# State scan of a four-layer kernel: the next batch's steps one state later, B and C rows by two transfers each

## The edit

- **Rows by two transfers.** Each row goes as a half with B and a half with C (128x512 each). The half with B waits for DVE's B products of four states before (`dbu_set`), the half with C for POOL's product of four states before (`hc_set`) and, since both count on one semaphore, for the landing of its own half with B. In SP's queue C of state n-1 stands behind B of state n. DVE waits for B alone, POOL for both.
- **The store** of a batch's `bc` stands behind the half with B of state 12 of the batch before, no longer at the batch's own start.
- **One state later:** the gate product (j = 1 to 2) and `row_stats` (5 to 6) on DVE; `take_xnT`, `activate`, `take_low`, `soft_parts`, `take_back`, `take_rows` and `apply_norm` on ACT; `project_low` and `project_dt` on PE (`project_z` one earlier); `inverse_std` on POOL. Of the step size ACT's exponential and two additions move from `soft_parts` to state 9, ahead of the logarithm, and POOL's first piece from state 8 to 9.
- **The eight gathers** on POOL in the scan, four in batch 0 (j = 4 to 7) and four in batch 1 (j = 0 to 3), all stand in batch 0 (j = 4, 5, 6, 7, 8, 10, 14, 15). ACT's `scale_fetched` for them stands at state 4 of batch 1 instead of 5.

```
+        STORE_AT = 12
+        FETCH_AT = (4, 5, 6, 7, 8, 10, 14, 15)
...
+            def spread_c(n):
+                k = n % 4
+                sp.wait_ge(bc_loaded[k], 32 * (n // 4) + 16)
+                if n >= 4:
+                    sp.wait_ge(hc_set, n - 3)
+                sp.dma_start(bc_all[k][:, S:2 * S], bc_rows[n:n + 1, S:2 * S].to_broadcast([P, S])).then_inc(bc_loaded[k], 16)
...
             def spread_rows(b):
-                if b:
-                    store_rows(b)
-                else:
+                if b == 0:
...
                     if n >= 4:
-                        sp.wait_ge(hc_set, n - 3)
-                    sp.dma_start(bc_all[j % 4], bc_rows[n:n + 1, :].to_broadcast([P, 2 * S])).then_inc(bc_loaded[j % 4], 16)
+                        sp.wait_ge(dbu_set, EH * (n - 3))
+                    sp.dma_start(bc_all[j % 4][:, 0:S], bc_rows[n:n + 1, 0:S].to_broadcast([P, S])).then_inc(bc_loaded[j % 4], 16)
+                    if j == STORE_AT and b < NB - 1:
+                        store_rows(b + 1)
+                    if j > 0:
+                        spread_c(n - 1)
+                spread_c(n)
...
                 if x > 0:
-                    act.wait_ge(act_step, steps.n)
-                    steps.link(A(u2, u1, ACT.Exp, scale=-1.0))
                     for h in range(EH):
                         last = A(delta[x % 2][:, h, :], bank(LOOSE[h]), ACT.Relu)
                     last.then_inc(relu_set, 1)
-                    steps.link(A(u1, u2, ACT.Identity, bias=1.0))
-                    A(u3, u1, ACT.Copy, bias=-1.0).then_inc(soft_one, 1)
+
+            def soft_rest(x):
+                act.wait_ge(act_step, steps.n)
+                steps.link(A(u2, u1, ACT.Exp, scale=-1.0))
+                steps.link(A(u1, u2, ACT.Identity, bias=1.0))
+                A(u3, u1, ACT.Copy, bias=-1.0).then_inc(soft_one, 1)
...
-                        if after and j == 1:
+                        if after and j == 2:
                             gate_sum(b - 1)
...
-                    if b == 0 and 4 <= j < 8:
-                        fetch(3 * QT + (j - 4) // 2, j % 2)
-                    if b == 1 and j < 4:
-                        fetch(3 * QT + 2 + j // 2, j % 2)
-                    if j in (8, 10, 11, 12) and b < NB - 1:
+                    if b == 0 and j in FETCH_AT:
+                        fetch(3 * QT + FETCH_AT.index(j) // 2, FETCH_AT.index(j) % 2)
+                    if j in (9, 10, 11, 12) and b < NB - 1:
                         next(size)
```

More of the change, by code:

```diff
@@ L1017, in states @@
                         convolve(b + 1, j - 4)
-                    if before and j == 6:
+                    if before and j == 7:
                         project_low(b + 1)
-                    if before and j == 7:
+                    if before and j == 8:
                         project_dt(b + 1)
-                    if before and j in (10, 11):
-                        project_z(b + 1, j - 10)
+                    if before and j in (9, 10):
+                        project_z(b + 1, j - 9)
                     if after and j == 13:
@@ L1398, in states @@
                         scale_rows(b + 1)
-                    if before and j == 1:
+                    if before and j == 2:
                         take_xnT(b + 1)
@@ L1409, in states @@
                         late_apply(b + 2)
-                    if before and j == 5:
+                    if before and j == 6:
                         activate(b + 1)
                         act.preload_act_table_set(LN_EXP)
-                    if before and j == 6:
+                    if before and j == 7:
                         take_low(b + 1)
-                    if before and j == 7:
+                    if before and j == 8:
                         soft_parts(b + 1)
                     if before and j == 9:
+                        soft_rest(b + 1)
                         soft_log(b + 1)
-                    if after and j == 3:
+                    if after and j == 4:
                         take_back(b - 1)
-                    if after and j == 4:
+                    if after and j == 5:
                         take_rows(b - 1)
-                    if after and j == 10:
+                    if after and j == (11 if before else 10):
                         apply_norm(b - 1)
@@ L1964, in state @@
             def state(n, j, between):
-                dve.wait_ge(bc_loaded[j % 4], 16 * (n // 4 + 1))
+                dve.wait_ge(bc_loaded[j % 4], 32 * (n // 4) + 16)
                 if n >= NS and j == 0:
@@ L1987, in between @@
                             added_stats(b + 2)
-                        if after and j == 1:
+                        if after and j == 2:
                             gate_sum(b - 1)
-                        if after and j == 5:
+                        if after and j == 6:
                             row_stats(b - 1)
@@ L2120, in states @@
                                     bc_all[j % 4][:, S:2 * S].unsqueeze(1).to_broadcast([P, own, S]), ALU.mult).then_inc(hc_set, 1)
-                    if j == 5 and b > 0:
+                    if j == 6 and b > 0:
                         inverse_std(1, b - 1)
```

5 lines of the change are left out of this document (3 added, 2 removed).

## The program it belongs to

```
x_act = silu(causal_conv(x_in));  dt_lr, B, C = split(x_act @ W_x)
delta = softplus(dt_lr @ W_dt + b_dt);  A = -exp(A_log)        # 256 channels, 16 states
h[t]  = exp(delta[t] * A) * h[t-1] + (delta[t] * x_act[t]) * B[t]
y[t]  = sum over the 16 states of h[t] * C[t]  + x_act[t] * D
out   = (y * silu(z)) @ W_out
```

## Where the time went without the edit

| | |
|---|---|
| median of 3 runs | 665.01 us (663.41 to 665.39) |
| the profiled execution, its own time | 662.23 us |
| its span, first to last instruction | 660.4 us |
| state scan in it, first B product to last scan | 229.27 to 472.13 us |
| DVE busy over the span | 453.6 us (69%) |
| PE busy / POOL busy / ACT busy | 529.6 / 374.9 / 334.9 us |

### One profiled run, no edit

The page is one execution under the profiler, slowest core; times in us unless marked ns, Lnnn a source line. Parts: engine busy times, 40 slices in busy tenths (PEclk is TensorE's granted clock), DMA queues, the critical chain, the costliest instruction groups (busy, mean ns, idle before and its releaser), DMA issues.

```text
span 660.4 us, 9558 instructions
## 1 busy us (share of the span) xinstructions
PE 529.6 (80%) x3244; PEld 415.0 (63%) x3244; DVE 453.6 (69%) x987; ACT 334.9 (51%) x622; POOL 374.9 (57%) x306
## 2 busy tenths in 40 slices
PE   8988888997959495559546966898787889898994
PEld 5666558996837353447345735543356789898974
DVE  3444682653613799979897999999868554545585
ACT  3444551442413679644984596788150344444444
POOL 1011106455455178997898599789641666566640
PEclk9989998997988887759965995899898999999997
DMA  4234002742121455544225434534100111111213
GB/s 128 76 137 161 30 1 58 254 156 60 49 53 51 126 192 175 171 165 161 106 103 189 140 129 131 176 133 154 48 18 4 41 41 45 41 40 43 73 62 94
DMA packets 33679, 66.29 MB, mean 100 GB/s; under 512 B 6449, under 2 KB 20342, under 8 KB 33120
## 3 DMA queue, kind: packets, MB, share of 16 engines
q1 hardware_dynamic: 27136, 44.31, 20.6%
q0 software_dynamic: 4768, 9.32, 5.6%
q10 hardware_dynamic: 1728, 12.06, 5.1%
HBM read 57.60 MB, written 8.52 MB: 100 GB/s over the span
## 4 chain that ended last, share of the span: by engine, by line
PE 39%; DVE 17%; POOL 15%; issue 13%; ACT 7%; another core or an unknown queue 6%; DMA 2%; POOLq 0%; DVEq 0%; ACTq 0%
POOL w L2119 6%; PE ps L762 5%; PE ps L734 5%; PE ps L770 5%; PE ps L746 4%; PE ps L738 4%; POOL wide L2119 4%; DVE wide L1978 3%; DVE ps L1971 2%; PE ps L828 2%; DVE w L1978 2%; DVE work L1650 1%; DMA w<-bc_rows 1%; POOL work L2081 1%
## 5 line engine op out<-in xcount | busy, mean ns | idle before, releaser
L2207 POOL DMA_INDIRECT rows<-xn_rows,source x78 | 77.0, 987 | 81.2 <-DVE place L1659 24.8
L1978 DVE TENSOR_TENSOR_SCAN wide<-work,ps 128x512 f32<-128x512 f32 x86 | 99.8, 1203 | 0.4 <-ACT work L1356 0.4
L1971 DVE TENSOR_TENSOR ps<-ps,w 128x512 f32<-128x512 f32 x128 | 81.6, 684 | 6.2 <-DMA w<-bc_rows 6.0
L2119 POOL TENSOR_TENSOR wide<-wide,w 128x1024 f32<-128x1024 f32 x22 | 52.0, 2362 | 28.0 <-DVE wide L1978 27.8
L1356 ACT ACTIVATE work<-work,a_neg 128x512 f32<-128x512 f32 x86 | 56.6, 710 | 14.2 <-DVE wide L1978 6.5
L1709 DVE TENSOR_TENSOR wide<-wide,ps 128x512 f32<-128x512 f32 x39 | 26.8, 687 | 51.3 <-PE ps L738 29.1
L926 PE MATMUL ps<-ident,w 128*128 128x128 f32 x192 | 36.7, 354 | 26.4 <-POOL w L2119 26.4
L1699 DVE COPY xT<-ps 128x128 f32<-128x128 f32 x78 | 22.1, 286 | 50.8 <-remote 23.9
L762 PE MATMUL ps<-xT,wide 128*128 128x128 f32 x312 | 44.9, 290 | 10.1 <-DVE xT L1699 8.3
L926 PEld LDWEIGHTS ps<-ident,w 128*128 128x128 f32 x192 | 30.2, 185 | 35.2 <-POOL w L2119 32.3
L926 PE MATMUL ps<-ident,wide 128*128 128x128 f32 x192 | 32.5, 325 | 24.4 <-POOL wide L2119 24.3
(11 more groups left out here) (347 smaller groups left out, 1261.7 us busy)
## 6 DMA issues: line engine op xcount, KB each, us to landing
w<-bc_rows SPq DMA_DIRECT2D x64, 512.0 KB, 3.8
w<-in_w ACTq DMA_DIRECT2D x2, 2304.0 KB, 9.2
wg<-in_wg ACTq DMA_DIRECT2D x1, 2304.0 KB
wu<-in_wu ACTq DMA_DIRECT2D x1, 2304.0 KB
wd<-in_wd ACTq DMA_DIRECT2D x4, 576.0 KB
w<-y_choice SPq DMA_DIRECT2D x8, 256.0 KB, 2.8
y_slots<-yout SPq DMA_DIRECT2D x20, 64.0 KB
rows<-xn_rows,source POOLq DMA_INDIRECT x78
```

Source lines behind the costliest of these rows:

```text
L1971: V.tensor_tensor(dbu[:, h, :], du[:, h, :], bc_all[j % 4][:, 0:S], ALU.mult).then_inc(dbu_set, 1)
L1978: V.tensor_tensor_scan(st[n % 3][:, h, :], dA[n % 3][:, h, :], dbu[:, h, :], 0.0, ALU.mult, ALU.add).then_inc(st_set if h else st_half, 1)
L2119: G.tensor_tensor(hc[j % 4][:, 0:own, :], st[n % 3][:, 0:own, :], bc_all[j % 4][:, S:2 * S].unsqueeze(1).to_broadcast([P, own, S]), ALU.mu ...
L2207: G.indirect_dma_start(out=xin[i % RING][:, :], out_offset=None, in_=xn_rows, in_offset=bass.IndirectOffsetOnAxis(ap=source[:, i:i + 1], a ...
```

## Timing with the edit

Change in run time: -0.9%.

The changed kernel took **659.56 us** (median of 8 runs, 657.39 to 662.65) against 664.73 for the kernel before in the same comparison: ratio **0.991 [0.989, 0.994]**. A second comparison on another chip gave 0.995 [0.990, 0.999]. Forecast were 661.6 and a ratio of 0.995. The profiled execution took 657.73 us with a span of 655.9, 4.5 less than before. Of these, 3.1 lie between the first scan's start and the last one's end.

What follows compares the result with a forecast made beforehand. DVE was taken to set the pace, POOL's lateness causing waits: 3.2 us at state 34 (0.1 lost contained) plus 0.2 at the next boundary gave 3.4 us, so 661.6 us; own range 660 to 663.5, 8 in 10 from 658.0 to 665.2.

Steps and rivals of the forecast that it cites:

- The bound and the ceiling: In the scan, DVE sets the pace; its waits, together 12.7 us, are the most any edit can bring.
- The rows: DVE's 6.0 us of row waits go as DMA waits; a half lands in 3.8 us.
- The gathers: On POOL in batch 0, each costs 1.17 us; three extra end the product of state 15 3.5 us later, at 296.8.
- End of batch 0: Scan of state 18 at 299.75 against 299.65 before: -0.1 us, row waits turning into waits for POOL and PE.
- Batch 1 to state 34: State 23 starts 1.63 us earlier, POOL hardly follows; scan of state 34 at 362.3 instead of 365.55, 3.2 us gained.
- Batch 2 to the end: Batch 2 starts 3.2 us early, the gate product's 0.24 us wait goes; 3.4 us gained in all.
- The part set at nothing: ACT's burst that cost 0.81 us at 391.55, with `apply_norm` next to silu of z: between +0.8 and -1 us.
- After the scan: Nothing is changed behind the scan, so the rest moves as a whole.
- The end of batch 0: Rival: all waits there go too, POOL's extra 3.5 us being hidden; 6.9 us gained, 658.1 us; chance 0.12.
- ACT was not late at state 24: Rival: ACT late in batch 1, 2.8 us waited for, 664.4 us; chance 0.21 together with half rows no earlier.
- Rows that come no earlier: Rival: C's half, waiting for POOL, holds SP's queue; 665 us; chance 0.21 together with ACT late.
- Gathers held up by DVE: Rival: each gather waits for DVE's pair of scans, costing 2.32 us more; 3.6 us slower, 668.6 us; chance 0.07.

Runs made afterwards that it cites:

- the second profile: The changed kernel once more, no edit, against the kernel before on another chip: 665.75 us against 670.68, ratio 0.995 [0.990, 0.999].
- the late steps early: The change with gathers early, plus POOL's, ACT's and DVE's steps for the gathered rows moved earlier in batch 1; ratio to the kernel before 0.980 [0.976, 0.984].
- the halves alone: The kernel before with the half rows and the early store and nothing else; ratio to the kernel before 0.999 [0.995, 1.002].
- the gathers early: The change with five gathers ahead of state 0 and three behind the products of states 0, 1 and 4; ratio to the kernel before 0.983 [0.977, 0.989].
- the gathers early with whole rows: The change with its gathers moved early, whole rows replacing the halves and the early store; ratio to the kernel before 0.993 [0.990, 0.997].
- the gathers alone: The kernel before with all eight gathers in batch 0 and ACT's scaling one state earlier; ratio to the kernel before 1.002 [0.998, 1.005].

## Review

### Why the prediction was right

*The sum.* Forecast were 3.4 us; the medians of the first comparison differ by 5.2, and the second gives 3.5 by its ratio, with intervals of 3.8 to 7.6 and 0.5 to 6.5 us. In the profiled execution it is 0.8 ahead of the scan, 3.1 in it and 0.6 behind it, and only the middle one belongs to the change; in the second profile it is 2.3. So the scan gave a little less than forecast, and the first comparison more: its 659.56 us lie below the forecast's own range of 660 to 663.5 and inside that of 8 in 10. Some 2 us of its 5.2 are not found in the scan, the forecast has no term for them, and no run here says where they come from. Of DVE's 12.7 us of waits 10.4 and 10.9 are there in the two profiles, where 9 were forecast.

*The bound and the ceiling.* DVE sets the pace and at most 12.7 us were to be had: the kernel with the late steps early took all but 1.6 us of the waits away, with scans of 229.0 against 241.7.

*The rows.* The 6.0 us went as DMA waits and came back, in the change as waits for POOL (6.5) and for `du` (2.1), as the forecast said; for PE's sums DVE now waits less, 0.9 us in one profile and not at all in the other, where it was 3.4. In the halves alone they came back as waits for PE. The 3.8 us for a half were 3.4. SP now waits 113 us for products ahead of C's halves, and nobody waits for SP.

*The gathers.* 1.17 us each were 1.18. POOL's stretch without a pause was 42 us and not 44: the wait of 1.88 ahead of 298.63 is its end; no term of the sum hangs on it. The product of state 15 was to end at 296.8, which is 66.3 from the first scan's start; it ended at 66.4.

*End of batch 0.* Forecast was the scan of state 18 0.1 later; the two profiles have it 0.4 later and 0.4 earlier. DVE's gate product started 68.5 and 67.6 us behind the first scan's start, where 68.1 was forecast.

*Batch 1 to state 34.* Forecast 3.2 earlier, measured 2.7 and 3.6. The gate product comes after a second whole state and no longer waits (360.92, no wait). The 1.63 us that ACT's wait cost at state 23 went, but the runs show that they were no part of the gain: with the gathers as before ACT waits 4.23 us and the scan of state 34 is where it is in the change, with its product of state 15 3.55 us earlier. In the forecast that wait stood apart and POOL held the end; that was right. That the price of the gathers (3.5 us at state 18) and ACT's wait cancel, it did not say.

*Batch 2 to the end.* Forecast 3.4 in all; 3.1 and 2.3 measured. The part set at nothing, between 0.8 won and 1 lost, ACT in batch 2 around the silu of z, was 0.58 us of waits in one profile (and 0.30 in batch 3) and 0.28, 1.25 and 0.87 in the other, where it was 0.81 before: the second profile lost 1.6 there, more than the forecast allowed, and that is what it was short of.

*After the scan* everything was to move as a whole. It took 0.6 us less, with 1.60 less of one wait of DVE. Where PE had its full clock there, that wait was gone, and other kernels with the change's edits have it, so it does not go back to what the change moved (last section).

*The rivals.* The end of batch 0 did not gain, POOL forbade it, and the kernel with the gathers early shows the gain once POOL is free: 5.4 us at state 18. ACT was not late at state 24: PE's second convolution was read by ACT 87.4 us behind the first scan's start (317.11), where 87.0 was forecast; the decay ran from 319.02 to 320.35, and DVE scanned that state at 320.95 without a wait. Rows that come no earlier: no. Gathers held up by DVE: no, 0.981 to 1.097 us. The Trainium skill, page SBUF — State Buffer, section "Who interferes with whom", says that an instruction of VectorE with at most one input in SBUF, outside the two-port modes, does not contend with GpSimd; the trace agrees, with gathers at 0.990 us in the median beside such scans and B products.

### What to carry over

A wait names what came last, not what sets the time: taking 6 us of row waits away alone brought 0.3, since the next wait stood right behind it. Look for the engine whose queue has had no pause for many states, count the instructions ahead of the one that others need, and move what can go into its pauses: here eight gathers taken out of that stretch, five of them into a pause of 13 us, gave 6.2 to 7.0 us of the scan, more than the whole change (2.3 to 3.1). An edit that does little alone can pay beside another (the halves: 0.3 us alone, some 2 beside the later gate product), and one that is part of the whole may bring nothing (the gathers), so undo one at a time from the whole as well as adding one to the old.

### What the hardware showed

TensorE's granted clock went with shifts of the scan's end as large as some of those measured here; no run set it. The windows of the two profiles of the changed kernel at the same place of batch 2 (first the first profile; stretch, length, busy PE, PEld, DVE, ACT, POOL, clock, DMA):

```profile
362.00:370.00 8.00, 7.82 (x57) 6.70 (x58) 8.00 (x10) 3.79 (x7) 5.77 (x3) 1.00 0.52 179
```
```profile
366.20:374.20 8.00, 8.00 (x46) 6.21 (x45) 8.00 (x10) 3.89 (x7) 5.11 (x3) 0.78 0.61 170
```

With a mean of 0.78 instead of 1.00 there (1.00 is the level of 2.4 GHz) the convolutions that follow came 1.2 us later, counted from the first scan's start (376.21 against 370.83), ACT's steps behind them too, and the decays of states 43 and 45 kept DVE waiting 1.25 and 0.87 us:

```profile
399.04 2.33 DVE L1994 TENSOR_TENSOR_SCAN wide<-work,ps 128x512 f32<-128x512 f32 x2 [1.25 <-ACT work L1370]
...
406.85 2.33 DVE L1994 TENSOR_TENSOR_SCAN wide<-work,ps 128x512 f32<-128x512 f32 x2 [0.87 <-ACT work L1370]
```

Of all thirteen profiles, two have a lower clock in the 8 us from the start of the scan of state 34 on, the second of the change (0.73) and the gathers early with whole rows (0.79); the other eleven have 0.99 or 1.00. In these two alone the scan of state 43 waits (1.25 and 1.26 us), and that of state 45 waits 0.87 us in both.

At the end of the scan it is the same. The wait of 1.6 us for PE's last sums, gone in both profiles of the change, is there in the one with the gathers early. The 8 us from 2 us ahead of the last scan's end, before, in the change, and with the gathers early:

```profile
470.13:478.13 8.00, 5.22 (x8) 2.07 (x8) 6.13 (x11) 0.00 (x0) 3.92 (x2) 0.79 0.00 0
```
```profile
466.23:474.23 8.00, 4.91 (x18) 2.65 (x19) 6.38 (x11) 0.00 (x0) 3.93 (x2) 1.00 0.00 0
```
```profile
467.01:475.01 8.00, 5.40 (x8) 2.01 (x8) 5.95 (x11) 0.00 (x0) 3.94 (x2) 0.79 0.00 0
```

Of the thirteen profiles, nine have 0.79 in this stretch, and in all nine the wait stands, with 1.4 to 1.8 us; four have 1.00 (the two of the change, the gathers early with whole rows, the late steps early), and it stands in none of them. In the 18 us ahead of that stretch PE had the full clock in twelve of the thirteen (0.91 in the gathers alone). Why it fell in some and not in others was not tried.
